# A router's matmul that waits for the reading of the rank counts instead of the end of the placing

## The diff under test

DVE's second operation of `places`, the last one that reads the counts from `pf`, now raises a new semaphore, `ranks_read`. Where PE waited for `placed` ahead of writing `pf`, it waits for `ranks_read` to the same value. The scatter on POOL still waits for `placed`. No operation is added or moved.

```diff
         ranked = sem("ranked")
+        ranks_read = sem("ranks_read")
         place_order = sem("place_order")
...
                 chained(dve.tensor_tensor(place[:, :, :], before_, over_u(filled[:, :]), ALU.add))
-                dve.tensor_tensor(filled[:, :], filled[:, :], pf[:, 64:64 + E], ALU.add)
+                dve.tensor_tensor(filled[:, :], filled[:, :], pf[:, 64:64 + E], ALU.add).then_inc(ranks_read, 1)
                 chained(dve.tensor_tensor(place[:, :, :], place[:, :, :], over_u(region[:, img % 2, :]), ALU.add))
...
                     if routes:
-                        pe.wait_ge(placed if new_image else route_in, i)
+                        pe.wait_ge(ranks_read if new_image else route_in, i)
...
                     if routes:
-                        pe.wait_ge(placed, i)
+                        pe.wait_ge(ranks_read, i)
                     for u in range(SUBS):
                         for h in range(HALVES):
                             last = pe.matmul(pf[:, 128 + u * E:128 + (u + 1) * E], tok_t[:, h, u * P:(u + 1) * P],
```

## What the kernel has to compute

```python
def _moe(tokens, router_w, w1, b1, w2, b2):
    logits = tokens @ router_w.T
    probs = softmax(logits)
    rw, re = top_k(probs, 2)
    rw = rw / max(rw.sum(-1), 1e-12)
    combine[n, re] = rw
    out = tokens
    for e in range(8):
        h = gelu(tokens @ w1[e] + b1[e])
        out = out + combine[:, e] * (h @ w2[e] + b2[e])

t = t + attention(ln(t))      # windows of 64 tokens, 8 heads
t = t + _moe(ln(t))
```

## Baseline

| what | before |
|---|---|
| time, median of 3 runs | 3906.96 us (3903.76 to 3908.46) |
| profiled execution | 3905.79 us, span 3903.6 us |
| granted TensorE clock, mean | 0.93 |
| PE busy | 3257.7 us (83%) |
| DVE busy | 2898.1 us (74%) |
| POOL busy | 1988.5 us (51%) |
| ACT busy | 1733.2 us (44%) |
| chain that ended last | PE 21%, DVE 15%, issue 5%, ACT 4%, POOL 4% |

### Its profile

The page is one execution under the profiler, slowest core; times in us unless marked ns, Lnnn a source line. Parts: engine busy times, 40 slices in busy tenths (PEclk is TensorE's granted clock), DMA queues, the critical chain, the costliest instruction groups (busy, mean ns, idle before and its releaser), DMA issues.

```text
span 3903.6 us, 70706 instructions
## 1 busy us (share of the span) xinstructions
PE 3257.7 (83%) x21394; PEld 2522.8 (65%) x21394; DVE 2898.1 (74%) x7338; ACT 1733.2 (44%) x3521; POOL 1988.5 (51%) x1974
## 2 busy tenths in 40 slices
PE   5899889998999888876777699998999899967741
PEld 2667667766777666654555577776777677756631
DVE  3988998999898999974777677766777687752222
ACT  2555555554555555542333244443445344433310
POOL 2666666666666766752333433334444544442234
PEclk9999999999999999997888799998999899989975
DMA  6999999999999999972111244435555555557754
GB/s 227 401 410 411 391 392 411 411 401 374 411 411 406 407 402 400 404 298 91 55 55 55 94 145 139 143 122 158 179 176 178 166 183 163 168 162 224 232 177 135
DMA packets 454653, 992.02 MB, mean 254 GB/s; under 512 B 76340, under 2 KB 253940, under 8 KB 453128
## 3 DMA queue, kind: packets, MB, share of 16 engines
q0 software_dynamic: 192000, 675.39, 44.7%
q1 hardware_dynamic: 262280, 312.11, 25.3%
HBM read 825.79 MB, written 161.52 MB: 253 GB/s over the span
## 4 chain that ended last, share of the span: by engine, by line
PE 21%; DVE 15%; issue 5%; ACT 4%; POOL 4%; SPq 3%; DMA 2%; ACTq 0%; DVEq 0%; POOLq 0%
PE ga L1777 3%; PE ph L1715 3%; PE fa L1767 3%; PE py L1724 3%; PE ga L1884 3%; PE pf L1915 2%; DVE ln_stats L1478 2%; POOL got L1183 2%; PE ga L1871 1%; DVE prob L1555 1%; DMA results<-ys 1%; DVE place L1387 1%; PE fa L1698 1%; DVE prob L1548 1%; DVE top L1547 1%
## 5 line engine op out<-in xcount | busy, mean ns | idle before, releaser
L351 POOL DMA_INDIRECT rows<-table,idx_all x1152 | 1100.9, 956 | 596.5 <-DVE mixed_sb L523 350.3
L684 PE MATMUL ps_conv<-sampled,weights 128*128 128x256 f32 x4608 | 1092.7, 380 | 0.0
L523 DVE SCALAR_TENSOR_TENSOR ps_acc<-rows,wts_all,ps_acc 128x256 f32<-128x256 f32 x2304 | 955.4, 481 | 137.3 <-ACT ps_acc L379 112.0
L684 PEld LDWEIGHTS ps_conv<-sampled,weights 128*128 128x128 f32 x4608 | 832.8, 191 | 89.7
L379 ACT ACTIVATE ps_acc<-rows,wts_all 128x256 f32<-128x256 f32 x1152 | 534.4, 476 | 620.4 <-DMA rows<-table,idx_all 440.1
L671 PE MATMUL ps_turn<-ident,mixed_sb 128*128 128x128 f32 x2304 | 370.3, 283 | 153.2 <-DVE mixed_sb L523 140.5
L523 DVE SCALAR_TENSOR_TENSOR mixed_sb<-rows,wts_all,ps_acc 128x256 f32<-128x256 f32 x1152 | 497.9, 473 | 0.0
L671 PEld LDWEIGHTS ps_turn<-ident,mixed_sb 128*128 128x128 f32 x2304 | 253.3, 141 | 345.6 <-DVE mixed_sb L523 298.3
L1155 POOL TENSOR_TENSOR ln_rs<-ln_var,c_power 128x4 f32<-128x4 f32 x64 | 65.8, 1028 | 692.2 <-DVE ln_var L1484 692.1
L1183 POOL DMA_INDIRECT got<-results,cidx x256 | 252.4, 986 | 294.2 <-DVE cidx L1633 223.0
L1724 PE MATMUL py<-w,hid_t 128*128 x1152 | 314.2, 396 | 95.5 <-DVE ys L1367 51.2
(11 more groups left out here) (187 smaller groups left out, 4434.6 us busy)
## 6 DMA issues: line engine op xcount, KB each, us to landing
w<-in_w SPq DMA_DIRECT2D x288, 256.0 KB, 3.3
xs<-slots SPq DMA_DIRECT2D x288, 128.0 KB, 2.1
results<-ys SPq DMA_DIRECT2D x288, 128.0 KB, 3.1
table<-tok SPq DMA_DIRECT2D x68, 512.0 KB, 8.7
rows<-table,idx_all POOLq DMA_INDIRECT x1152, 11.6
raw<-in_x SPq DMA_DIRECT2D x8, 2048.0 KB, 11.1
conv_raw<-conv_sb SPq DMA_DIRECT2D x32, 512.0 KB, 7.8
firsts<-first SPq DMA_DIRECT2D x32, 512.0 KB
```

What stands on the lines that cost most here:

```text
L351: pool.indirect_dma_start(rows[:, g % RING, :], None, tables[b], bass.IndirectOffsetOnAxis(idx_all[:, par, r, j, q, t:t + 1], 0))\
L523: ins = dve.scalar_tensor_tensor(mixed_sb[:, g % (2 * MIX), :] if corner == CORNERS - 1 else ps_acc[:, g % (2 * ACCS), :], rows[:, g % RIN ...
L684: last = pe.matmul(ps_conv[:, s % 2, m, :], weights[:, t, h, m * P:(m + 1) * P], sampled[:, pair % FILES, h, :], start=(t == 0 and h == 0 ...
```

## Expected

It took each step as a chain through PE, DVE and ACT with no engine full. Gains of 6 + 14 = 20 us gave 3907 - 20 = 3887 us, range 3864 to 3903.

## On the chip

Run time stayed within half a per cent, down by 0.4%.

| what | before | after |
|---|---|---|
| time, median of 12 runs each | 3907.71 us | 3892.84 us |
| ratio after to before, 95% interval | | 0.996 (0.9952 to 0.9969) |
| span of the profiled execution | 3903.6 us | 3885.5 us |

The account below looks back on a forecast made before the run.

Parts of the forecast that it names:

- 6 us beside the experts: After 2200 us, where experts run beside the attention: 18 waits of PE keep a quarter of their 25.0 us.
- 14 us in the first image: In the first image's steps: 7 waits of the router's product, 18.1 us in all, give back about 14 us.
- all of the gain held by POOL: Slow end of the range: POOL's adding holds DVE so that all the freed time is lost, 3903 us.
- The new wait is never the last one: Ahead of the router's product: counts are read by L1387, started at 2812.30, before the product's start at 2816.38.
- PE comes 1.50 us earlier, DVE 1.40: In the step shown: the product starts 1.50 us earlier on PE; DVE, which stood for the scores, gains 1.40 us at first.
- POOL's sum holds DVE's division to about the old time: Steps beside the experts: L1555, 1.40 us earlier, runs into POOL's L1136 and is held to about its old time.
- POOL's sum does not move: POOL's L1136 hangs on the placing and keeps its time, 2827.20 to 2829.57, in the step shown.
- In the first image DVE passes the division before POOL's sum: First image's steps, no experts between: DVE gets past L1555 before L1136 begins, keeping about 14 of 18.1 us.

## Looking back

### Why the prediction came near the time, and where its steps failed

The time of 3892.8 us lay in the range, close to the 3887 us forecast. The sum behind that forecast was 6 us beside the experts and 14 us in the first image, and it was wrong in both terms: the steps with experts gave about 20 us in the traces (1182.6 to 1162.2 us for 22 of them), and the first image lost 3.6 us (383.1 to 386.7). Two errors largely cancelled, which was luck. The 3903 us that it gave for all of the gain held by POOL rests on no row: with nothing kept its sum is 3907 us.

In what follows the scores are attention's products of queries and keys, which PE makes behind the router's product; the division is DVE's L1555 (L1556 after), which ends the softmax; POOL's sum is L1136 (L1137 after), which adds the convolution to the input of a later step. Distances in a step are counted from the end of its second layer norm.

**The main cause of the gain is TensorE's clock, which PE no longer loses to the idle time.** Before, PE stood 1.5 us ahead of the router's product, and the scores behind it took 3.30 us at a mean granted clock of 0.59; after, PE went on without a gap and they took 2.00 us at 1.00. With the old wait kept, and PE given three products that nobody reads to fill those 1.5 us in the steps with experts, the kernel took 3890.8 us against 3909.3: the whole gain, with the router's product starting 0.1 us earlier in the step read (4.54 us behind the second norm against 4.63). With the new wait in the steps with experts alone it took 3888.6 us. The Trainium skill, "TensorE: Matmul & The Clock Gate", section "What's actually happening", says that the clock gate follows how busy PE has lately been and passes 1.2 or 2.4 GHz. The rows agree: 0.50 where the scores took 3.74 us, and 1.00 where PE had not stood.

So the clock is enough for the gain. That the earlier start would not be enough by itself is not shown, as no run had it at the slow clock. An estimate from the rows: 1.67 us earlier and with the slow scores kept, DVE would reach its division at 16.05 us in place of 17.72, just where it came to it in a step of the kernel with PE kept busy (16.05). POOL's sum holds it from there in either case, so in such a step the two do not add. With the sum cut short they did: the clock was worth 34 us (3902.1 to 3868.3) and the new wait on top of it 37 (to 3831.1).

**"The new wait is never the last one" was right.** The waits for the placing ahead of the router's product went from 43.1 us to none; 10.0 us behind the copy of the turned tokens remained.

**"PE comes 1.50 us earlier, DVE 1.40" was too small.** It priced the wait and left out what the wait did to the products behind it. In the step read, the router's product began about 1.67 us earlier, the scores ended 3.35 us earlier, and DVE reached its division 3.2 us earlier.

**"POOL's sum holds DVE's division to about the old time" was right as a mechanism.** The division of two SBUF tiles took 3.68 us in place of 1.23, so that about 0.7 of the 3.2 us were left in that step. It ended 1.09 us behind the sum, and all 23 divisions that were held in the steps of that trace ended 1.08 to 1.13 us behind one. With that sum cut to 8 of its 512 columns in each half, the change was worth 71 us (3902.1 to 3831.1) in place of 15. The Trainium skill, "SBUF — State Buffer", section "Who interferes with whom", says that a DVE instruction with two SBUF inputs contends with a GpSimd instruction that reads SBUF. The 3.68 us with the whole sum and the 1.22 us with the cut one agree.

**"POOL's sum does not move" missed, and its move is what that step kept.** The sum began 15.45 us behind the second norm before and 14.74 after. Before, one of the eight scatter issues ahead of it on POOL met DVE's subtraction of the softmax (L1548) and took 1.70 us; after, the subtraction came 2.2 us earlier, and the same issue took 0.96. Before and after:

```profile
2823.85 1.23 DVE L1548 TENSOR_TENSOR prob<-prob,top 128x1024 f32<-128x1024 f32 x1
2824.22 1.70 POOL L1143 DMA_INDIRECT slots<-ctok,scat_idx  x1 [0.30 <-issue]
```

```profile
2823.38 0.96 POOL L1144 DMA_INDIRECT slots<-ctok,scat_idx  x1 [0.30 <-issue]
```

**Then why 20 us beside the experts and not 6?** The forecast took a quarter of the wait's 25.0 us, from one step in which DVE came to its division just as POOL's sum ended. But the steps before were uneven: where the scores fell wholly into the slow clock they took 3.74 us and the step 53.6 us, and DVE reached its division only after the sum. What the change returned there was kept as far as the point from which POOL holds DVE. With the whole sum the new wait brought the 22 steps 3 us under those with PE kept busy (1162.2 against 1165.2). With the cut sum it brought the kernel 37 us under it (3868.3 to 3831.1).

Half of the 20 us lies in four steps in which nothing held the division. The last two of the 22 have no such sum, and went from 50.4 to 47.2 and from 49.3 to 46.4 us. In two more the order turned round, as the timeline of one after the change shows:

```profile
3156.28 1.22 DVE L1556 TENSOR_TENSOR prob<-prob,inverse 128x1024 f32<-128x1024 f32 x1
3158.37 2.36 POOL L1137 TENSOR_TENSOR xl<-xl,yl 128x1024 f32<-128x1024 f32 x1
```

DVE was done before POOL began, as two scatter issues ahead of the sum had met DVE's work and taken 2.00 and 1.79 us. That step took 49.5 us, against 51.7 before and 51.0 for those that are held.

Four other steps lost 1.4 to 2.7 us of it again. After the change PE stands about 1.3 and 1.5 us later in a step, for the second half of the softmax and for the experts' hidden layer. In most steps it kept its clock behind that, but in these four the granted clock fell, to a mean of 0.50 to 0.72 over the next 5.3 us. The same stretch of two steps, of 51.0 and of 53.6 us, in windows of busy times (us, PE, PEld, DVE, ACT, POOL; then the granted clock):

```profile
2938.60:2943.90 5.30, 5.30 (x52) 4.76 (x54) 3.41 (x6) 4.14 (x11) 4.68 (x6) 1.00 0.62 171
2989.60:2994.90 5.30, 5.30 (x21) 4.83 (x22) 1.68 (x4) 2.33 (x6) 4.68 (x6) 0.50 0.54 158
```

**"In the first image DVE passes the division before POOL's sum" was the step that failed.** In the step read, the sum began 15.6 us behind the second norm and DVE came at 16.2, so it was held 1.7 us and ended where it had ended before. The router's product there still waited 1.11 us for the copy of the turned tokens and ran at half clock, so the gain at its start was 1.5 us and not 2.6. PE, early, waited for DVE later in the step, 2.85 us in place of 1.58, and ran slow for longer (a mean granted clock of 0.69 over 11 us from there, against 0.85), and the product of the values ended 1.4 us later than before. Of the seven steps with the wait four became 1.1 to 1.5 us longer, and two, in which the sum began at 14.7 us, 0.8 and 1.0 us shorter. With the old wait kept in the first image alone, its eight steps took 383.2 us again.

What stays open: the 4.4 us in the last stretch of the trace, in which only experts and outputs are left; and what decides in which steps the clock falls behind the same idle times.

### What to carry to other kernels

Price a PE wait with what it does to the products behind it: read their durations and granted clock, not only the idle time. Read more than one step: here the one that was read had little to give. Then follow the earlier work to the first instruction that shares something with another engine, here two SBUF inputs on DVE against a sum on POOL, and compare the two starting times to a few tenths of a microsecond: in these steps it decided whether the gain was kept. PE, made early, can wait in another place and lose its clock there, so that the same change helps one stage and harms another.

### What the runs showed of the hardware

A filler of 1.46 us on PE, in place of 1.50 us of idle time, kept the scores behind it at 2.00 us; such unread work was worth 18 us to this kernel (3909.3 to 3890.8).

DVE's operations on two SBUF tiles can hold POOL's scatter issues, too. An issue mostly takes 0.96 us; before the change 20 issues of the steps with experts took 1.11 to 1.76 us, and each of them ended 0.82 to 0.86 us behind the end of DVE's subtraction L1548.

Which of the two engines is held is not plain from the recorded starts. In the step with the whole sum DVE's division is recorded 0.22 us ahead of POOL's sum and was held 2.45 us; with the sum cut short it is recorded 0.21 us ahead and POOL was held, 1.09 us for a sum that takes 0.23 alone. POOL's recorded spans are rough, so the traces do not settle it.
